# The key mask of a cross attention: from a TensorE product into VectorE's pass for the maximum

## The chip, the cores and the metric

One core of a Trainium2 chip runs the whole program. The metric is the device time of one execution in microseconds. Five engines work side by side and meet at semaphores: TensorE (PE in the profile; PEld is its weight load), VectorE (DVE), ScalarE (ACT), GpSimd (POOL) and SyncE (SP), which starts the DMAs. SBUF is the working memory; PSUM, in eight banks, is what TensorE writes its products to.

## What is computed

Two layers of cross attention and mixture of experts over x of 4 x 256 x 256. The change lies in the second layer's cross attention: 16 query heads of 128, 8 key heads, 256 keys per batch element, and a mask over the keys.

```python
scores = jnp.einsum('bhtd,bhsd->bhts', q, k) / scale
mask = vision_mask[:, None, None, :]
scores = jnp.where(mask, scores, -jnp.inf)
attn = jax.nn.softmax(scores, axis=-1)
attn = jnp.nan_to_num(attn, nan=0.0)
out = jnp.einsum('bhts,bhsd->bhtd', attn, v)
out = out.transpose(0, 2, 1, 3).reshape(B, T_text, N_HEADS * HEAD_DIM)
return out @ Wo
```

## The kernel before

The program is written out by hand, stage by stage; in each stage every engine has its own list of instructions, and a wait on a semaphore stands before an instruction where it needs another engine's work. The stage of the change is `masked_cross_attention` (lines 1519 to 1861).

In its set-up the key weights are folded into the query weights and the output weights into the value weights, so that the keys and values are the context itself. Numbers of fp32 precision are carried as a rounded part and a rest: `split_matmul` (line 99) makes three products out of one (part by part, part by rest, rest by part), and all of them have line 104 in the profile. ScalarE writes the rounded part from PSUM, VectorE then subtracts it from PSUM and writes the rest.

The main loop goes over 64 units: 4 batch elements, 8 key heads each, two tiles of 128 query rows. A unit has the scores of two query heads, 128 rows by 2 x 256 keys, one PSUM bank; there are two such banks, taken in turn. Two units with one key head are a pair. Each engine runs a loop over steps s, and each kind of work lags behind by a fixed number of steps:

- TensorE, step s: on even s the queries of a later pair (12 products, `project_q`); the scores of unit s (line 1648: one bf16 product of 512 columns puts the mask, 0 or -1e30 per key, into the bank through `row0`, a matrix whose first row is ones; then six products of 256 columns add to it); the transposes of unit s-5 (line 1665); on even s the product with the values (six of 512 columns), on odd s the output projection (12 products). The scores of unit u wait until the exponentials of unit u-2 have left the bank. The value products wait for the rests of the transposed probabilities and for VectorE's line 1830.
- VectorE, step s: the negated maximum of unit s over both heads in one instruction (line 1809); the reciprocal of unit s-1's sums (1813); on odd s the rest of the queries (1818); the rest of the transposed probabilities of unit s-5 (1823); on odd s the rest of the attention output (1830). At the end of a batch element come the residual add and the next layer norm.
- ScalarE, step s: two exponentials of unit s from PSUM, one per head, with the negated maximum as bias and the sum as accumulator (line 1737), into a slot of `prob` (six slots); then the rounded parts for 1818, 1823 and 1830 (lines 1742, 1749, 1754).
- GpSimd scales the probabilities by the reciprocal sums (line 1858), in place.

So VectorE's maximum is followed by ScalarE's exponentials and copies, and these by VectorE's subtractions, in the order of both lists.

Of the kernel before, what the change touches and what calls it, by code (L numbers as in the profile page):

```python
# [19 lines left out]
BF16 = mybir.dt.bfloat16  # L20
U8 = mybir.dt.uint8
U32 = mybir.dt.uint32
ACT = mybir.ActivationFunctionType
ALU = mybir.AluOpType
AX = mybir.AxisListType

P = 128
BATCH, SEQ, DIM, CTX = 4, 256, 256, 128
# [4 lines left out]
BANK = 512  # L33
EPS = 1e-5
NEG = -1e30


A_HEADS, A_HD = 32, 8
# [22 lines left out]
def shape_constants():  # L61

    parts = {}
    parts["ident"] = np.eye(P)
    parts["causal"] = np.where(np.arange(P)[None, :] > np.arange(P)[:, None], NEG, 0.0)
    half = A_HD // 4
# [32 lines left out]
def split_matmul(pe, out, lhsT, rhs, start, stop):  # L99


    terms = ((0, 0), (0, 1), (1, 0))
    for n, (a, b) in enumerate(terms):
        mm = pe.matmul(out, lhsT[a], rhs[b], start=start and n == 0, stop=stop and n == len(terms) - 1)  # L104
    return mm
# [1413 lines left out]
def masked_cross_attention(nc, m, d):  # L1519
# [4 lines left out]
    GQ = D_HEADS // D_KV  # L1524
    SCALE = float(1.0 / np.float32(np.sqrt(D_HD)))
    NB = len(D_SCORE_BANKS)
    PSLOTS = 6
# [3 lines left out]
    PER_BATCH = D_KV * TPB  # L1531
    with ExitStack() as stack:
        t = Memory(nc, stack)
        qT = [t.sb("d_q_or_o", [P, D_HEADS, SEQ], F32R)]
        prob = t.sb("d_prob", [P, PSLOTS, GQ, SEQ])
        qT.append(t.sb("d_q_or_o_rest", [P, D_HEADS, SEQ], F32R))
        ln = Norm(t, "d_ln", TILES)
        mask8 = t.sb("d_mask8", [P, BATCH, SEQ], U8)
        mask = t.sb("d_mask", [P, BATCH, SEQ])
        mask_bf = t.sb("d_mask_bf", [P, BATCH, SEQ], BF16)  # L1540
        zero_bf = t.sb("d_zero_bf", [P, P], BF16)
        some = t.sb("d_some", [P, BATCH])
        ctx = t.sb("d_ctx", [P, TILES, CTX])
        h = m.inner
        hT = t.sb("d_hT", [P, 2, KD, TOK], F32R)
        to_q = t.sb("d_to_q", [P, 2, KD, D_HEADS, CTX], F32R)
        to_out = t.sb("d_to_out", [P, 2, D_HEADS, DIM], F32R)
        keys = t.sb("d_keys", [P, 2, 2, SEQ], F32R)
        vals = t.sb("d_vals", [P, 2, 2, TPB, CTX], F32R)
        wqT = m.wq[:].rearrange("p a n -> p (a n)").rearrange("p (h n) -> p h n", n=DIM)  # L1550
        wkT, wvT = (w[:].rearrange("p a n -> p (a n)").rearrange("p (j n) -> p j n", n=CTX) for w in (m.wk, m.wv))
        nmax, total, inv = (t.sb("d_" + s, [P, UNITS, GQ]) for s in ("nmax", "total", "inv"))
        probT = t.sb("d_probT", [P, 3, 2, TPB, GQ, SEQ], F32R)
        (s_mask, s_mask_bf, s_some, s_zero, s_w_ps, s_w, s_w_rest, s_hT_ps, s_hT, s_hT_rest, s_vals, s_c, s_c_rest, s_q_ps, s_q,
         s_q_rest, s_score, s_nmax, s_exp, s_inv, s_prob, s_probT_ps, s_probT, s_probT_rest, s_pv, s_o, s_o_rest, s_y, s_x) = (
            t.sem("d_" + s) for s in (
                "mask_in", "mask_bf", "some", "zero", "w_ps", "w", "w_rest", "hT_ps", "hT", "hT_rest", "vals", "c", "c_rest", "q_ps",
                "q", "q_rest", "score", "nmax", "exp", "inv", "prob", "probT_ps", "probT", "probT_rest", "pv", "o", "o_rest", "y", "x"))
        ps = m.ps
        TRANS, VALS, QS, Y = (2, 3), 4, (5, 6), 7  # L1560
# [2 lines left out]
        def score(u):  # L1563

            return ps[:, D_SCORE_BANKS[u % NB], :]

        def at_pair(s, lag):

            j, r = divmod(s - lag, TPB)
            return j if r == 0 and 0 <= j < PAIRS else None  # L1570
# [6 lines left out]
        def folded(n):  # L1577

            if n < D_KV:
                return [to_out[:, r, GQ * n:GQ * n + GQ, :].rearrange("p a n -> p (a n)") for r in range(2)]  # L1580
            k, g = divmod(n - D_KV, 4)
            return [to_q[:, r, k, 4 * g:4 * g + 4, :].rearrange("p a n -> p (a n)") for r in range(2)]
# [5 lines left out]
        with nc.Block() as block:  # L1588
# [11 lines left out]
            def _(pe):  # L1600
                ident = const(m, "ident")
                pe.wait_ge(m.s_d_weights, 64)
                for n in range(D_KV + FOLDS):
                    if n >= 8:
                        pe.wait_ge(s_w_rest, n - 7)
                    if n < D_KV:
                        mm = pe.matmul(ps[:, n % 8, :], wvT[:, n, :], m.wo[:, GQ * n:GQ * n + GQ, :].rearrange("p a n -> p (a n)"),
                                       start=True, stop=True)
# [30 lines left out]
                def scores(u):  # L1639

                    j, i = divmod(u, TPB)
                    b = j // D_KV
                    if u >= NB:
                        pe.wait_ge(s_exp, 2 * (u - NB + 1))
                    else:
                        pe.wait_ge(s_mask_bf, 2)
                        pe.wait_ge(s_hT_rest, TILES // 2)
                    pe.matmul(score(u).rearrange("p (a n) -> p a n", a=GQ), m.row0[:, :],
                              mask_bf[:, b:b + 1, :].to_broadcast([P, GQ, SEQ]), start=True, stop=False)
                    pe.wait_ge(s_q_rest, j + 1)  # L1650
                    pe.wait_ge(s_c_rest, b + 1)
                    for a in range(GQ):
                        mm = split_matmul(pe, score(u)[:, a * SEQ:(a + 1) * SEQ],
                                          [q[:, j % D_KV * GQ + a, i * P:(i + 1) * P] for q in qT],
                                          [keys[:, b % 2, r, :] for r in range(2)], False, a == GQ - 1)
                    mm.then_inc(s_score, 1)

                def turn(u):
# [55 lines left out]
            @block.scalar  # L1714
            def _(act):
                for n in range(D_KV + FOLDS):
                    act.wait_ge(s_w_ps, n + 1)
                    act.activation(folded(n)[0], ps[:, n % 8, :], ACT.Copy, scale=1.0 if n < D_KV else SCALE).then_inc(s_w, 1)
                for g in range(TILES // 2):
                    act.wait_ge(s_hT_ps, g + 1)  # L1720
                    act.activation(hT[:, 0, :, 2 * g * P:(2 * g + 2) * P], ps[:, g, :].rearrange("p (k n) -> p k n", k=KD), ACT.Copy)\
                       .then_inc(s_hT, 1)

                def context(b):

                    act.activation(keys[:, b % 2, 0, :], m.ctxT[:, b * SEQ:(b + 1) * SEQ], ACT.Copy)
                    act.wait_ge(s_vals, b + 1)
                    act.activation(vals[:, b % 2, 0, :, :], ctx[:, b * TPB:(b + 1) * TPB, :], ACT.Copy).then_inc(s_c, 1)

                context(0)  # L1730
                for s in range(FIRST, END):
                    if 0 <= s < UNITS:
                        act.wait_ge(s_nmax, s + 1)
                        if s >= PSLOTS:
                            act.wait_ge(s_probT_ps, s - PSLOTS + 1)
                        for a in range(GQ):
                            act.activation(prob[:, s % PSLOTS, a, :], score(s)[:, a * SEQ:(a + 1) * SEQ], ACT.Exp,  # L1737
                                           bias=nmax[:, s, a:a + 1], accum_out=total[:, s, a:a + 1]).then_inc(s_exp, 1)
                    j = at_pair(s, AT_Q_OUT)
                    if j is not None:  # L1740
                        act.wait_ge(s_q_ps, j + 1)
                        act.activation(of_pair(j)[0], ps[:, QS[j % 2], :], ACT.Copy).then_inc(s_q, 1)
                    u = s - AT_TURN
                    if 0 <= u < UNITS:
                        j, i = divmod(u, TPB)
                        act.wait_ge(s_probT_ps, u + 1)
                        if j >= 3 and i == 0:
                            act.wait_ge(s_pv, j - 2)
                        act.activation(probT[:, j % 3, 0, :, :, i * P:(i + 1) * P],
                                       ps[:, TRANS[u % 2], :].rearrange("p (k a n) -> p k a n", k=TPB, a=GQ), ACT.Copy).then_inc(s_probT, 1)  # L1750
                    j = at_pair(s, AT_O_OUT)
                    if j is not None:
                        act.wait_ge(s_pv, j + 1)
                        act.activation(of_pair(j)[0], ps[:, VALS, :], ACT.Copy).then_inc(s_o, 1)
                    b, r = divmod(s + 5, PER_BATCH)
                    if r == 0 and 1 <= b < BATCH:
                        context(b)

            @block.vector
            def _(dve):  # L1760

                layernorm_variance(dve, ln, lambda i: m.x[:, i, :], 0)
                dve.wait_ge(s_mask, 16)
                dve.tensor_copy(mask[:, :, :], mask8[:, :, :]).then_inc(s_mask_bf, 1)
                dve.wait_ge(s_mask_bf, 1)
                dve.tensor_scalar(mask_bf[:, :, :], mask[:, :, :], -1.0, -NEG, ALU.add, ALU.mult).then_inc(s_mask_bf, 1)
                dve.tensor_reduce(some[:, :], mask[:, :, :], AX.X, ALU.max).then_inc(s_some, 1)
                dve.memset(zero_bf[:, :], 0.0).then_inc(s_zero, 1)

# [36 lines left out]
                for s in range(FIRST, END + 1):  # L1806
                    if 0 <= s < UNITS:
                        dve.wait_ge(s_score, s + 1)
                        dve.tensor_reduce(nmax[:, s, :], score(s).rearrange("p (a n) -> p a n", a=GQ), AX.X, ALU.max,  # L1809
                                          negate=True).then_inc(s_nmax, 1)  # L1810
                    if 0 <= s - 1 < UNITS:
                        dve.wait_ge(s_exp, 2 * s)
                        dve.reciprocal(inv[:, s - 1, :], total[:, s - 1, :]).then_inc(s_inv, 1)  # L1813
# [5 lines left out]
                    u = s - AT_TURN  # L1819
# [11 lines left out]
                    b, r = divmod(s + 6, PER_BATCH)  # L1831
                    if r == 0 and 1 <= b < BATCH:
                        context(b)
                    b, r = divmod(s + 4, PER_BATCH)
# [3 lines left out]
                    if j is not None and j % D_KV == D_KV - 1:  # L1838
                        b = j // D_KV
# [3 lines left out]
                    b = ended(s, AT_VARIANCE)  # L1843
# [3 lines left out]
                    b = ended(s, AT_RESULT)  # L1847
# [466 lines left out]
```

## Time and profile before

| | us |
|---|---|
| median of three runs | 1378.56 (1376.52 to 1378.83) |
| the profiled execution | 1378.11, span 1376.3 |
| scores of the 64 units, first to last start | 906.14 to 1127.56 |
| TensorE busy in the span | 1273.0 (92%) |
| VectorE, ScalarE, GpSimd busy | 714.1, 659.0, 532.6 |

All times of the trace count from the start of the span. Busy time of TensorE is that of its instructions' rows, whose ends are modelled, so a product's row is longer than the time for which it holds the array; what a product holds is read from the distance of starts. The granted clock is given as a share of 2.4 GHz.

### The profile page before, as it was taken

What the parts mean: (1) busy time and instruction counts of PE and PEld (TensorE: products, weight loads), DVE (VectorE), ACT (ScalarE), POOL (GpSimd) and SP (SyncE); (2) the same over time, 40 slices, a digit from 0 to 9 for tenths busy, and PEclk for the clock granted to TensorE, in tenths of its full rate; (3) what the DMA queues carried; (4) which work ended last, traced back from release to release, by engine and by line L of the source; (5) the groups of instructions that cost most, each with busy time, mean ns of one, the idle gap of its engine ahead of it and who ended that gap; (6) DMA issues with size and microseconds to landing.
All of it is one profiled execution on the core that took longest, in us unless ns stands there. A gap on an engine that the chain in (4) does not pass through costs nothing. (4 is left out here: it accounts for less than half of the span.)

```text
span 1376.3 us, 22701 instructions
## 1 busy us (share of the span) xinstructions
PE 1273.0 (92%) x8184; PEld 1017.5 (74%) x8184; DVE 714.1 (52%) x1609; ACT 659.0 (48%) x1668; POOL 532.6 (39%) x505
## 2 busy tenths in 40 slices
PE   5899987899999999978999999998999988999998
PEld 4666654667677676668888888788888877878885
DVE  5477634555656645354333333665566554633336
ACT  3776643555555555533443443365555553334333
POOL 3411005444534544324555555122322221455546
PEclk9999997899999999989999999999999998999999
DMA  7011101000000000051111110000000001333432
GB/s 234 20 36 32 31 9 47 1 1 1 1 2 1 1 1 1 1 176 47 46 46 46 46 53 16 20 2 1 1 1 1 1 1 58 104 107 111 120 88 92
DMA packets 43328, 55.22 MB, mean 40 GB/s; under 512 B 6593, under 2 KB 36033, under 8 KB 42977
## 3 DMA queue, kind: packets, MB, share of 16 engines
q1 hardware_dynamic: 43232, 53.97, 13.1%
q8 instruction: 58, 0.95, 0.3%
q14 instruction: 38, 0.30, 0.1%
HBM read 48.58 MB, written 1.18 MB: 36 GB/s over the span
## 5 line engine op out<-in xcount | busy, mean ns | idle before, releaser
L104 PE MATMUL ps<-c_hT,c_w_parts 128*128 128x512 f32 x768 | 181.8, 393 | 0.6 <-DVEq L1436 0.6
L104 PEld LDWEIGHTS ps<-c_hT,c_w_parts 128*128 128x128 f32 x768 | 143.6, 190 | 29.1 <-issue 0.7
L104 PE MATMUL ps<-e_hT,e_up 128*128 128x512 f32 x576 | 141.1, 398 | 0.1
L1492 POOL TENSOR_TENSOR c_act<-c_hidden,c_act 128x512 fp32r<-128x512 f32 x64 | 81.6, 1297 | 132.1 <-ACT c_act L1392 132.1
L1858 POOL TENSOR_TENSOR d_prob<-d_prob,d_inv 128x512 f32<-128x512 f32 x64 | 66.6, 1041 | 166.4 <-DVE d_inv L1813 166.1
L104 PEld LDWEIGHTS ps<-e_hT,e_up 128*128 128x128 f32 x576 | 110.0, 191 | 25.1 <-DVE e_hidden L2101 0.5
L1226 POOL TENSOR_TENSOR b_prob<-b_prob,b_inv 128x256 f32<-128x256 f32 (+1 forms) x128 | 103.4, 828 | 57.1 <-DVE b_inv L1095 57.0
L1174 ACT ACTIVATE b_prob<-ps,b_nmax 128x128 f32<-128x128 f32 (+1 forms) x256 | 105.0, 421 | 15.8 <-DVE b_nmax L1100 14.9
L1737 ACT ACTIVATE d_prob<-ps,d_nmax 128x256 f32<-128x256 f32 x128 | 59.5, 470 | 101.7 <-DVE d_nmax L1809 101.7
L1163 ACT ACTIVATE b_probT<-ps 128x512 f32<-128x512 f32 x64 | 38.2, 597 | 140.8 <-PE ps L973 140.8
L1389 ACT ACTIVATE c_sil<-ps 128x512 f32<-128x512 f32 x64 | 38.3, 598 | 136.2 <-PE ps L104 136.2
L696 DVE TENSOR_REDUCE a_nmax<-ps 128x2 fp32r<-128x512 f32 x128 | 81.5, 685 | 42.1 <-PE ps L583 41.9
L104 PEld LDWEIGHTS ps<-c_w_parts,c_act 128*128 128x128 f32 x768 | 96.3, 191 | 8.5 <-DVE c_gate L1259 5.0
L104 PE MATMUL ps<-c_w_parts,c_act 128*128 128x256 f32 x768 | 97.3, 282 | 5.6 <-DVE c_gate L1259 4.6
L1432 DVE TENSOR_TENSOR c_hidden<-c_sil,ps 128x512 f32<-128x512 f32 x64 | 43.9, 688 | 111.5 <-ACT c_sil L1389 111.3
L1100 DVE TENSOR_REDUCE b_nmax<-ps 128x2 f32<-128x256 f32 (+1 forms) x128 | 65.2, 550 | 62.0 <-PE ps L960 61.6
L2215 POOL TENSOR_TENSOR e_act<-e_gated,e_act 128x512 fp32r<-128x512 f32 x48 | 66.3, 1392 | 68.7 <-ACT e_act L2047 68.7
L721 ACT ACTIVATE a_prob<-ps 128x512 f32<-128x512 f32 x128 | 73.3, 606 | 36.8 <-PE ps L572 36.8
L956 PE MATMUL ps<-b_kT,b_qT 64*128 64x128 f32 (+1 forms) x768 | 76.4, 305 | 14.4 <-ACT b_prob L1174 14.4
L2101 DVE TENSOR_TENSOR e_hidden<-e_sil,ps 128x512 f32<-128x512 f32 x48 | 33.0, 687 | 103.2 <-ACT e_sil L2041 103.1
L1467 DVE SCALAR_TENSOR_TENSOR x<-ps,c_gate,x 128x256 f32<-128x256 f32 x128 | 53.1, 477 | 56.5 <-PE ps L104 56.5
L956 PEld LDWEIGHTS ps<-b_kT,b_qT 64*128 64x128 f32 x768 | 54.1, 189 | 37.6 <-ACT b_prob L1174 21.8
(330 smaller groups left out, 2887.4 us busy)
## 6 DMA issues: line engine op xcount, KB each, us to landing
c_w<-in_L_ffn_w SPq DMA_DIRECT2D x48, 256.0 KB, 3.1
e_raw<-in_e_blocks SPq DMA_DIRECT2D x24, 384.0 KB, 3.3
e_spread<-e_weights SPq DMA_DIRECT2D x16, 384.0 KB, 4.4
a_kz<-a_kT SPq DMA_DIRECT2D x128, 32.0 KB, 1.8
e_spread<-e_weights SPq DMA_DIRECT2D x16, 256.0 KB, 4.1
wq<-in_L_ffn_wq SPq DMA_DIRECT2D x1, 2048.0 KB, 11.5
wo<-in_L_ffn_wo SPq DMA_DIRECT2D x1, 2048.0 KB, 16.7
wq<-in_L_xattn_Wq SPq DMA_DIRECT2D x1, 2048.0 KB, 11.4
```

What stands on the lines that cost most here:

```text
L104: mm = pe.matmul(out, lhsT[a], rhs[b], start=start and n == 0, stop=stop and n == len(terms) - 1)
L696: dve.tensor_reduce(places[:, 2 * pair:2 * pair + 2, MAXROW], ps[:, s % BANKS, :].rearrange("p (c n) -> p c n", c=2), AX.X, ALU.max, negat ...
L721: act.activation(prob[:, h % PSLOTS, :], ps[:, BANKS + h % BANKS, :], ACT.Exp).then_inc(s_exp, 1)
L956: pe.matmul(score(j, i)[:, a, :], qT[lo:lo + B_HD, n % 2, q_part, r, i * P:(i + 1) * P], kT[lo:lo + B_HD, b % 2, k_part, c, 0:(i + 1) * P] ...
L1100: dve.tensor_reduce(nmax[:, TPB * j + i, :], score(j, i), AX.X, ALU.max, negate=True).then_inc(s_nmax, 1)
L1174: act.activation(prob[:, u % PSLOTS, a, 0:keys], score(j, i)[:, a, :], ACT.Exp, bias=nmax[:, u, a:a + 1], accum_out=total[:, u, a:a + 1]). ...
L1226: pool.tensor_tensor(p, p, inv[:, u, :].unsqueeze(2).to_broadcast([P, 2, keys]), ALU.mult).then_inc(s_prob, 1)
L1467: dve.scalar_tensor_tensor(out=x, in0=ps[:, 4 + n % 2 * 2 + i // 2, i % 2 * DIM:(i % 2 + 1) * DIM], scalar=g, in1=x, op0=ALU.mult, op1=ALU ...
L1492: pool.tensor_tensor(act_in[:, n % 2, 1, a, :], hidden[:, n % 2, a, :], act_in[:, n % 2, 0, a, :].bitcast(F32), ALU.subtract).then_inc(s_a ...
L1737: act.activation(prob[:, s % PSLOTS, a, :], score(s)[:, a * SEQ:(a + 1) * SEQ], ACT.Exp, bias=nmax[:, s, a:a + 1], accum_out=total[:, s, a ...
L1858: pool.tensor_tensor(p, p, inv[:, u, :].unsqueeze(2).to_broadcast([P, GQ, SEQ]), ALU.mult).then_inc(s_prob, 1)
L2215: pool.tensor_tensor(act_in[:, n % ACTS, 1, :], gated[:, n % GATED, :], act_in[:, n % ACTS, 0, :].bitcast(F32), ALU.subtract).then_inc(s_a ...
```

## The change

The product with the mask goes; the scores' first product starts the bank. The mask is kept as fp32 numbers of 0 or -1e30 (`away`). VectorE makes two passes per unit, one per head: each adds `away` to the scores in PSUM, negates, writes the result to the unit's slot of `prob` in SBUF, and keeps the minimum, which is the negated maximum. ScalarE takes the exponential from that slot and in place, with scale -1; the first exponential waits for the first pass and the second for the second. The wait for a free slot of `prob` (the transposes of unit s-6) moves from ScalarE to VectorE. TensorE's wait for a free bank is now for the minima of unit u-2.

```diff
-        mask_bf = t.sb("d_mask_bf", [P, BATCH, SEQ], BF16)
+        away = t.sb("d_away", [P, BATCH, SEQ])
...
                     if u >= NB:
-                        pe.wait_ge(s_exp, 2 * (u - NB + 1))
+                        pe.wait_ge(s_nmax, GQ * (u - NB + 1))
                     else:
-                        pe.wait_ge(s_mask_bf, 2)
                         pe.wait_ge(s_hT_rest, TILES // 2)
-                    pe.matmul(score(u).rearrange("p (a n) -> p a n", a=GQ), m.row0[:, :],
-                              mask_bf[:, b:b + 1, :].to_broadcast([P, GQ, SEQ]), start=True, stop=False)
...
-                                          [keys[:, b % 2, r, :] for r in range(2)], False, a == GQ - 1)
+                                          [keys[:, b % 2, r, :] for r in range(2)], True, True)
...
-                        act.wait_ge(s_nmax, s + 1)
-                        if s >= PSLOTS:
-                            act.wait_ge(s_probT_ps, s - PSLOTS + 1)
                         for a in range(GQ):
-                            act.activation(prob[:, s % PSLOTS, a, :], score(s)[:, a * SEQ:(a + 1) * SEQ], ACT.Exp,
+                            act.wait_ge(s_nmax, GQ * s + a + 1)
+                            act.activation(prob[:, s % PSLOTS, a, :], prob[:, s % PSLOTS, a, :], ACT.Exp, scale=-1.0,
                                            bias=nmax[:, s, a:a + 1], accum_out=total[:, s, a:a + 1]).then_inc(s_exp, 1)
...
                         dve.wait_ge(s_score, s + 1)
-                        dve.tensor_reduce(nmax[:, s, :], score(s).rearrange("p (a n) -> p a n", a=GQ), AX.X, ALU.max,
-                                          negate=True).then_inc(s_nmax, 1)
+                        if s >= PSLOTS:
+                            dve.wait_ge(s_probT_ps, s - PSLOTS + 1)
+                        if s == 0:
+                            dve.wait_ge(s_away, 2)
+                        for a in range(GQ):
+                            dve.tensor_tensor_reduce(out=prob[:, s % PSLOTS, a, :], in0=score(s)[:, a * SEQ:(a + 1) * SEQ],
+                                                     in1=away[:, s // PER_BATCH, :], scale=-1.0, scalar=FLT_MAX, op0=ALU.add,
+                                                     op1=ALU.min, accum_out=nmax[:, s, a:a + 1]).then_inc(s_nmax, 1)
```

## Rows read from the trace of the kernel before

**Rows 1.** The page's first part: busy us, share of the span, instructions.
```profile
PE 1273.0 (92%) x8184; PEld 1017.5 (74%) x8184; DVE 714.1 (52%) x1609; ACT 659.0 (48%) x1668; POOL 532.6 (39%) x505
```
**Rows 2.** Window of the scores: length, then PE, PEld, DVE, ACT, POOL, clock, DMA, GB/s.
```profile
906.14:1127.56 221.42, 207.98 (x1507) 189.17 (x1506) 128.04 (x282) 121.71 (x374) 66.41 (x65) 0.99 0.00 1
```
**Rows 3.** Windows of line 1648, the mask product, alone: length, PE, PEld, clock, DMA.
```profile
954.92:990.02 35.10, 3.90 (x10) 0.95 (x11) 1.00 0.01 1
1021.60:1049.68 28.08, 3.12 (x8) 0.76 (x9) 1.00 0.00 1
1081.24:1109.32 28.08, 3.12 (x8) 0.76 (x9) 1.00 0.00 1
```
**Rows 4.** Timeline of TensorE in one even pair: start us, length us, instruction, idle before.
```profile
968.96 0.39 PE L1648 MATMUL ps<-d_mask_bf,row 128*128 128x512 bf16 x1
...
969.43 0.28 PE L104 MATMUL ps<-d_keys,d_q_or_o_rest 128*128 128x256 f32 x1
...
969.78 0.28 PE L104 MATMUL ps<-d_keys,d_q_or_o_rest 128*128 128x256 f32 x1
...
971.74 0.39 PE L1648 MATMUL ps<-d_mask_bf,row 128*128 128x512 bf16 x1
...
975.98 0.39 PE L1648 MATMUL ps<-d_mask_bf,row 128*128 128x512 bf16 x1
```
**Rows 5.** Timeline of VectorE in the same pair.
```profile
970.10 0.69 DVE L1809 TENSOR_REDUCE d_nmax<-ps 128x2 f32<-128x512 f32 x1
...
972.37 0.69 DVE L1823 TENSOR_TENSOR d_probT<-ps,d_probT 128x512 fp32r<-128x512 f32 x1 [1.50 <-ACT d_probT L1749]
972.98 0.68 DVE L1809 TENSOR_REDUCE d_nmax<-ps 128x2 f32<-128x512 f32 x1
```
**Rows 6.** Timeline of ScalarE in the same pair.
```profile
970.83 0.47 ACT L1737 ACTIVATE d_prob<-ps,d_nmax 128x256 f32<-128x256 f32 x1 [1.68 <-DVE d_nmax L1809]
971.20 0.19 ACT L1737 ACTIVATION_READ_ACCUMULATOR d_prob<-ps,d_nmax 128x1 f32 x1
...
971.74 0.59 ACT L1749 ACTIVATE d_probT<-ps 128x512 fp32r<-128x512 f32 x1
```
**Rows 7.** Timeline early in the stage, VectorE's maxima and TensorE's value products.
```profile
925.57 0.68 DVE L1809 TENSOR_REDUCE d_nmax<-ps 128x2 f32<-128x512 f32 x1
...
928.43 0.68 DVE L1809 TENSOR_REDUCE d_nmax<-ps 128x2 f32<-128x512 f32 x1
...
932.49 0.68 DVE L1809 TENSOR_REDUCE d_nmax<-ps 128x2 f32<-128x512 f32 x1
...
932.72 1.63 PE L104 MATMUL ps<-d_probT,d_vals 128*128 128x512 f32 x6 [3.43 <-DVE d_q_or_o_rest L1830]
```
**Rows 8.** Groups by line and form, the stage: busy us, mean ns, idle before.
```profile
L1809 DVE TENSOR_REDUCE d_nmax<-ps 128x2 f32<-128x512 f32 x64 | 43.7, 684 | 3.3 <-PE ps L104 3.1
...
L1648 PE MATMUL ps<-d_mask_bf,row 128*128 128x512 bf16 x64 | 25.1, 393 | 0.0
...
L1813 DVE RECIPROCAL d_inv<-d_total 128x2 f32<-128x2 f32 x64 | 9.9, 155 | 1.0 <-ACT d_prob L1737 0.9
```
**Rows 9.** Groups by line and form, VectorE in the whole span.
```profile
L1467 DVE SCALAR_TENSOR_TENSOR x<-ps,c_gate,x 128x256 f32<-128x256 f32 x128 | 53.1, 477 | 56.5 <-PE ps L104 56.5
...
L1061 DVE TENSOR_TENSOR b_mul<-ps,consts 128x256 f32<-128x256 f32 x76 | 28.3, 413 | 0.0
```
**Rows 10.** Groups by line and form, ScalarE in the whole span.
```profile
L1392 ACT ACTIVATE c_act<-c_hidden 128x512 fp32r<-128x512 f32 x64 | 40.2, 628 | 12.2 <-DVE c_hidden L1432 12.2
L1749 ACT ACTIVATE d_probT<-ps 128x512 fp32r<-128x512 f32 x64 | 38.4, 599 | 5.8 <-PE ps L1665 5.8
...
L1184 ACT ACTIVATE b_oT<-ps 128x256 f32<-128x256 f32 x64 | 25.4, 397 | 2.5 <-PE ps L988 2.5
...
L1726 ACT ACTIVATE d_keys<-ctxT 128x256 fp32r<-128x256 f32 x4 | 1.8, 444 | 0.0
```
**Rows 11.** Window of 40 us inside the stage, columns as in Rows 2.
```profile
1000.00:1040.00 40.00, 38.06 (x278) 34.53 (x277) 23.30 (x53) 21.44 (x65) 12.13 (x12) 1.00 0.01 1
```

More of the change, by code:

```diff
@@ L35 @@
 NEG = -1e30
+FLT_MAX = float(np.finfo(np.float32).max)
 A_HEADS, A_HD = 32, 8
@@ L1553, in masked_cross_attention @@
         probT = t.sb("d_probT", [P, 3, 2, TPB, GQ, SEQ], F32R)
-        (s_mask, s_mask_bf, s_some, s_zero, s_w_ps, s_w, s_w_rest, s_hT_ps, s_hT, s_hT_rest, s_vals, s_c, s_c_rest, s_q_ps, s_q,
+        (s_mask, s_away, s_some, s_zero, s_w_ps, s_w, s_w_rest, s_hT_ps, s_hT, s_hT_rest, s_vals, s_c, s_c_rest, s_q_ps, s_q,
          s_q_rest, s_score, s_nmax, s_exp, s_inv, s_prob, s_probT_ps, s_probT, s_probT_rest, s_pv, s_o, s_o_rest, s_y, s_x) = (
             t.sem("d_" + s) for s in (
-                "mask_in", "mask_bf", "some", "zero", "w_ps", "w", "w_rest", "hT_ps", "hT", "hT_rest", "vals", "c", "c_rest", "q_ps",
+                "mask_in", "away", "some", "zero", "w_ps", "w", "w_rest", "hT_ps", "hT", "hT_rest", "vals", "c", "c_rest", "q_ps",
                 "q", "q_rest", "score", "nmax", "exp", "inv", "prob", "probT_ps", "probT", "probT_rest", "pv", "o", "o_rest", "y", "x"))
@@ L1763, in _ @@
                 dve.wait_ge(s_mask, 16)
-                dve.tensor_copy(mask[:, :, :], mask8[:, :, :]).then_inc(s_mask_bf, 1)
-                dve.wait_ge(s_mask_bf, 1)
-                dve.tensor_scalar(mask_bf[:, :, :], mask[:, :, :], -1.0, -NEG, ALU.add, ALU.mult).then_inc(s_mask_bf, 1)
+                dve.tensor_copy(mask[:, :, :], mask8[:, :, :]).then_inc(s_away, 1)
+                dve.wait_ge(s_away, 1)
+                dve.tensor_scalar(away[:, :, :], mask[:, :, :], -1.0, -NEG, ALU.add, ALU.mult).then_inc(s_away, 1)
                 dve.tensor_reduce(some[:, :], mask[:, :, :], AX.X, ALU.max).then_inc(s_some, 1)
```

## The prediction

> **What bounds the kernel now.** I went from the page to the stage, and from the stage to one pair of its units. The page's first part says that TensorE is busy 92% of the span [rows 1], but that is an average over stages. The edit lies in the masked cross attention, whose 64 units of scores run from 906.14 to 1127.56 us, 221.4 us in which TensorE is busy 208.0 and VectorE 128.0 at a granted clock of 0.99 [rows 2]. So at first sight TensorE sets the pace, and a product taken from it comes back whole. The timeline says more. In three stretches with 10, 8 and 8 mask products, 26 in 91.26 us, the pace is 7.02 us for two units, 3.51 each [rows 3], and there TensorE goes without a gap: mask products at 968.96, 971.74 and 975.98, one pair in 7.02 [rows 4].
>
> In the same pair VectorE and ScalarE pass the work to and fro. VectorE's maximum starts at 970.10; ScalarE's first exponential follows at 970.83, its next work (the copy of transposed probabilities) at 971.74; VectorE subtracts from that copy at 972.37 and takes its next maximum at 972.98 [rows 5, 6]. Each hop waits for the other engine, so neither is busy much, and yet this is a closed loop. How fast it goes by itself is seen early in the stage, where the maxima follow each other at 925.57, 928.43 and 932.49, while TensorE has waited 3.43 us for VectorE's remainder of line 1830 before its value products at 932.72 [rows 7]. That is 2.86 + 4.06 = 6.92 us per pair. **So there are two bounds, 7.02 and 6.92, a tenth apart.** Time taken off TensorE alone is worth 0.10 us per pair; the rest depends on what the edit does to the loop.
>
> **The change part by part.**
>
> *Mask product off TensorE.* From the mask product's start (968.96) to the third of the six score products (969.43) are 0.47 us [rows 4]. The third and the sixth (969.78) are 0.35 us apart, 0.117 per product of 256 columns, so the mask product holds 0.47 - 2 x 0.117 = 0.235 us, not the 0.39 of its row [rows 8], as products are pipelined. 64 times 0.235 is 15.0 us; the pair would need 7.02 - 0.47 = 6.55 us on TensorE.
>
> *One maximum over 128x512 becomes two passes over 128x256 with an accumulator, writing SBUF.* No such instruction is in the trace. The maximum takes 0.684 us [rows 8]. A plain tensor-tensor of 128x256 from PSUM takes 0.413 us [rows 9]. ScalarE's exponentials show what an accumulator costs there: a second instruction of 0.19 us, which starts 0.37 us after the start of an exponential of 0.47 us and so ends 0.09 us after it [rows 6]. I take L, the time from the pass's start to its minimum, as 0.413 + 0.09 = 0.50 us. Bounds: 0.41 (the accumulator costs nothing) and, at two cycles per element, 0.84: 0.68 for 256 elements plus 0.155 for a small instruction by the reciprocal's row [rows 8]. I stay near the lower end because the nearest rows with two inputs, one in PSUM, run a 128x256 scalar-tensor-tensor in 0.477 us, per-partition scalar included [rows 9]. For T, from the start of the first pass to that of the second, I take 0.33 us (0.60 for 512 elements, from the subtraction at 972.37 to the maximum at 972.98 [rows 5], less the 0.27 between the rows of 512 and of 256 elements, 0.684 and 0.413) plus 0.07 for the accumulator's instruction: 0.40.
>
> *Exponentials read SBUF.* ScalarE copies 128x512 from SBUF in 0.628 us and from PSUM in 0.599 [rows 10], 0.03 more; for 128x256 it is 0.444 against 0.397, 0.05 more. I take 0.05 each: 0.91 us for both [rows 6] becomes 1.01.
>
> *The loop's new step.* Before, from the maximum's start to ScalarE's next work: 971.74 - 970.10 = 1.64 us. After: 0.50 + 0.04 (hand-over, 970.79 to 970.83) + 1.01 = 1.55. The second exponential needs the second minimum at T + L + 0.04 = 0.94, and ScalarE is free for it at 0.54 + 0.505 = 1.04, so the second pass is hidden. **The loop's step is 0.09 us shorter.**
>
> *Sum.* 63 steps lie between the 64 maxima. In 26 of them TensorE sets the pace and the loop has 0.05 per step in hand: each gains 0.05 + 0.09 = 0.14, under TensorE's limit of 0.235. Of the other 37 I leave six out, in which the pipeline fills; 31 follow the loop and gain 0.09. 26 x 0.14 + 31 x 0.09 = 3.6 + 2.8 = 6.4 us. The profiled execution took 1378.11 us (span 1376.3); the median of the three runs is 1378.56. 1378.1 - 6.4 = **1371.7 us**.
>
> *Edits at nothing.* The wait for the probability slot moves from ScalarE to VectorE; behind it stand the reciprocal and three subtractions, for which POOL and TensorE wait. TensorE transposes unit u-6 before it computes the scores of unit u, and VectorE waits for those anyway; without that cover it would wait for TensorE at every step, at TensorE's pace of 6.55 / 2 = 3.28 us. The reciprocal comes 2T - 0.60 = 0.2 us later, and POOL's scaling with it; its result is transposed four steps later. TensorE's bank is free after the minima and not after the exponentials, but it waits for neither now. The mask as fp32 is one pass in the set-up.
>
> **The rivals.**
>
> *TensorE stays the bound* (chance 0.05): the loop shrinks by more than TensorE can use. With L at 0.41 and exponentials at 0.97 the step is 1.42, 0.22 shorter: 26 x 0.235 + 31 x 0.22 = 12.9 us, 1365 us. For it: nothing in the trace forces the accumulator to cost time. Against it: ScalarE's does.
>
> *No change* (0.24): the accumulator is read only after the pass has ended, L = T = 0.413 + 0.155 = 0.57. The second exponential then starts at 0.57 + 0.57 + 0.04 = 1.18 and ScalarE's next work at 1.69, 0.045 later than now: 26 x 0.005 - 31 x 0.045 = -1.3, 1379.4 us. The case covers 1375.5 to 1381. What TensorE saves becomes waiting for VectorE. Next to this stands a rule of the Trainium skill, "Perfetto Trace Analysis", section "Optimizing Scalar/DVE Operations": a VectorE instruction has an overhead of about 125 ns on PSUM, twice its 60 ns on SBUF, and two passes pay it twice. The spacing of 0.60 us is 0.06 over twice the 0.27 of 256 elements [rows 5, 8, 9], half the page's; by the page's figure L would be 0.56, T 0.46, the step 0.03 shorter and the estimate 26 x 0.08 + 31 x 0.03 = 3 us, 1375 us.
>
> *Slower: the pass runs at half rate* (0.26). Place: the start of every step of the loop. At 0.60 us spacing and L = 0.60 + 0.155 = 0.755, T = 0.67, the second exponential waits until 1.465, ScalarE's next work until 1.97, 0.33 late: 26 x 0.28 + 31 x 0.33 = 17.5 us, **1395.6 us**; at L = T = 0.84 it is 0.575 late, 31.5 us, 1410 us. The point from which it decides: where L + T is over 1.095, the second exponential comes late enough to make the step longer than now by the excess; at 1.17 the excess of 0.07 costs 26 x 0.02 + 31 x 0.07 = 2.7 us, 0.2%. For it: the instruction has two streams, a running minimum and an output, which no row shows together. Against it: the 0.477 us above. A rule speaks for it: the Trainium skill, "Vector Engine (DVE) Microarchitecture Reference", section "Points that are easy to get wrong", says that the scalar-tensor-tensor shape with two SBUF sources that are not bf16 runs at half throughput, since no read port is left for the accumulator. Here one source is in PSUM, and no row has two SBUF sources with an accumulator.
>
> **How the numbers follow.** The forecast (1368 to 1375.5) has 0.45. About 0.2% (2.8 us) is what a measurement of this kernel can tell from no change. Faster: 0.45 + 0.05 = 0.50. Same 0.24. Slower 0.26. The range goes from the TensorE-bound case, 1365, up into the half-rate case, to 1396, with some 0.14 left above and a few hundredths below. The forecast's own range is 1368 to 1375.5; what lies outside it is mostly slower.
>
> **What the changed profile would show.** The mask product's row of 64 is gone, and 64 units take some 215 us. The passes: 128 rows of about 0.41 us and a reading of the accumulator 0.09 us behind; two minima of one unit 0.40 apart. The exponentials at about 0.50 to 0.52 us. The pace in the even stretches 6.74 us per pair, with VectorE's maxima and not TensorE's products without a gap: TensorE waits for line 1830's remainder up to 0.2 us per pair. Waits of that size leave the clock alone: the window from 1000 to 1040 us holds 1.9 us without a busy TensorE and has a granted clock of 1.00 [rows 11]. The forecast falls if L + T passes 1.17, if the exponentials from SBUF cost over 0.1 more, or if the second exponential waits for its minimum.

## The result, and the profile after the change

The changed kernel takes 1365.19 us (median of 4 runs, 1364.53 to 1366.12) against 1377.64 for the kernel before in the same session: the ratio is 0.991, with a 95% interval of 0.9893 to 0.9927. That is 12.4 us faster, where 6.4 were forecast. The direction was right and the gain came out about twice as large as the sum said. The profiled execution took 1366.12 us.

The first part of the page after the change (engine, busy us, share of the span, instructions), to be held against [rows 1]:

```profile
span 1364.2 us, 22764 instructions
...
PE 1260.3 (92%) x8120; PEld 1013.2 (74%) x8120; DVE 720.0 (53%) x1801; ACT 663.7 (49%) x1668; POOL 532.0 (39%) x505
```

TensorE has 64 products fewer, VectorE 192 instructions more: one maximum per unit became two passes and two readings of the accumulator. TensorE's share of 92% is unchanged, so the average again says nothing about what was won.

The groups of the stage by line and form after the change (instruction and count, then busy us and mean ns, then idle time before and its releaser), answering to [rows 8, 10]:

```profile
L1733 ACT ACTIVATE d_prob<-d_prob,d_nmax 128x256 f32<-128x256 f32 x128 | 64.1, 502 | 86.3 <-DVE d_nmax L1810 86.3
...
L1810 DVE CUSTOM_DVE_ANT_0 d_prob<-ps,d_away 128x256 f32<-128x256 f32 x128 | 48.8, 420 | 3.8 <-PE ps L105 3.8
...
L1745 ACT ACTIVATE d_probT<-ps 128x512 fp32r<-128x512 f32 x64 | 37.1, 580 | 5.8 <-PE ps L1663 5.8
...
L1810 DVE DVE_READ_ACCUMULATOR2_ANT d_nmax<- 128x1 f32 x128 | 10.8, 84 | 0.0
```

The new pass takes 0.42 us and the reading of its accumulator 0.084. The exponentials from SBUF take 0.502, and the copy behind them 0.580 instead of 0.599.

VectorE and ScalarE in one step after the change, two timelines (start us, length us, instruction, idle before), answering to [rows 5, 6]:

```profile
974.86 0.42 DVE L1810 CUSTOM_DVE_ANT_0 d_prob<-ps,d_away 128x256 f32<-128x256 f32 x1
975.21 0.09 DVE L1810 DVE_READ_ACCUMULATOR2_ANT d_nmax<- 128x1 f32 x1
975.21 0.42 DVE L1810 CUSTOM_DVE_ANT_0 d_prob<-ps,d_away 128x256 f32<-128x256 f32 x1
975.56 0.09 DVE L1810 DVE_READ_ACCUMULATOR2_ANT d_nmax<- 128x1 f32 x1
...
976.94 0.69 DVE L1825 TENSOR_TENSOR d_probT<-ps,d_probT 128x512 fp32r<-128x512 f32 x1 [1.22 <-ACT d_probT L1745]
977.55 0.41 DVE L1810 CUSTOM_DVE_ANT_0 d_prob<-ps,d_away 128x256 f32<-128x256 f32 x1
...
981.48 0.42 DVE L1810 CUSTOM_DVE_ANT_0 d_prob<-ps,d_away 128x256 f32<-128x256 f32 x1
```

```profile
975.33 0.51 ACT L1733 ACTIVATE d_prob<-d_prob,d_nmax 128x256 f32<-128x256 f32 x1 [1.34 <-DVE d_nmax L1810]
...
975.84 0.49 ACT L1733 ACTIVATE d_prob<-d_prob,d_nmax 128x256 f32<-128x256 f32 x1
...
976.34 0.58 ACT L1745 ACTIVATE d_probT<-ps 128x512 fp32r<-128x512 f32 x1
```

Here the surprise is to be seen. The reading of the accumulator starts at 975.21, together with the second pass, and ends at 975.30, only 0.02 us behind the end of the first pass (975.28). By the means of the passes it is 0.01: they follow each other at 0.345 us, and 0.345 + 0.084 = 0.43 us from a pass's start to its minimum, where the pass itself takes 0.42. ScalarE starts at 975.33. From the pass (974.86) to ScalarE's next work (976.34) are 1.48 us, against 1.64 before [rows 5, 6]. From that copy to VectorE's subtraction are 0.60 (976.34 to 976.94), against 0.63. A whole step, 974.86 to 977.55, takes 2.69 us instead of 2.88 (970.10 to 972.98, [rows 5]), and a pair, 974.86 to 981.48, 6.62 instead of 7.02.

The stage from the first maximum to the start of the last, before and after the change (columns as in [rows 2]):

```profile
907.27:1129.37 222.10, 208.66 (x1513) 189.90 (x1513) 129.29 (x286) 121.81 (x373) 66.58 (x65) 0.99 0.00 1
```

```profile
907.46:1118.91 211.45, 196.65 (x1451) 185.47 (x1450) 134.59 (x475) 126.06 (x373) 66.50 (x65) 0.98 0.00 1
```

The stage is 10.65 us shorter. TensorE is busy 12.0 us less, and its idle time (length less busy) went from 13.4 to 14.8. The other 1.5 us of the 12.1 between the two spans lie outside this window, 1.6 of it behind the last maximum; that stretch differs from 244.2 to 247.2 us among the profiles of this study, whether its kernel touches it or not, and I lay nothing of it to the change.

Who sets the pace after the change is seen from a window of five pairs of the even stretch, and from VectorE's first passes early in the stage, where TensorE waits:

```profile
955.10:988.06 32.96, 32.96 (x252) 31.64 (x251) 20.73 (x70) 20.62 (x60) 10.40 (x10) 1.00 0.01 1
```

```profile
924.99 0.42 DVE L1810 CUSTOM_DVE_ANT_0 d_prob<-ps,d_away 128x256 f32<-128x256 f32 x1
...
931.53 0.42 DVE L1810 CUSTOM_DVE_ANT_0 d_prob<-ps,d_away 128x256 f32<-128x256 f32 x1
...
935.98 0.42 DVE L1810 CUSTOM_DVE_ANT_0 d_prob<-ps,d_away 128x256 f32<-128x256 f32 x1 [1.43 <-PE ps L105]
```

The loop by itself now takes 6.54 us per pair (924.99 to 931.53). The five pairs take 6.59 each, and TensorE has no gap in them; 6.58 is what its products need per pair, as the kernel with the copies first shows below. So in the even stretches TensorE sets the pace again.

### The profile page after: what moved, and what is told of

It is laid out like the page before. It is cut to its first block and busy times, and to the rows that moved or that the text cites. A ratio compares the mean times of both kernels' runs of the same rounds, so it can differ in the third digit from the quotient of the medians.

```text
span 1364.2 us, 22764 instructions
## 1 busy us (share of the span) xinstructions
PE 1260.3 (92%) x8120; PEld 1013.2 (74%) x8120; DVE 720.0 (53%) x1801; ACT 663.7 (49%) x1668; POOL 532.0 (39%) x505
## 5 line engine op out<-in xcount | busy, mean ns | idle before, releaser
L1733 ACT ACTIVATE d_prob<-d_prob,d_nmax 128x256 f32<-128x256 f32 x128 | 64.1, 502 | 86.3 <-DVE d_nmax L1810 86.3
L957 PEld LDWEIGHTS ps<-b_kT,b_qT 64*128 64x128 f32 x768 | 54.1, 189 | 37.6 <-ACT b_prob L1175 21.9
```

The costliest lines, as they stand in the source:

```text
L957: pe.matmul(score(j, i)[:, a, :], qT[lo:lo + B_HD, n % 2, q_part, r, i * P:(i + 1) * P], kT[lo:lo + B_HD, b % 2, k_part, c, 0:(i + 1) * P] ...
L1733: act.activation(prob[:, s % PSLOTS, a, :], prob[:, s % PSLOTS, a, :], ACT.Exp, scale=-1.0, bias=nmax[:, s, a:a + 1], accum_out=total[:, s ...
```

## The experiments

The ratio of each experiment is to the kernel before, run beside it. Every window shown with an experiment runs from the first maximum to the start of the last.

**One part alone: the product goes, the loop stays.** To the kernel before:

```diff
-                    pe.matmul(score(u).rearrange("p (a n) -> p a n", a=GQ), m.row0[:, :],
-                              mask_bf[:, b:b + 1, :].to_broadcast([P, GQ, SEQ]), start=True, stop=False)
...
-                                          [keys[:, b % 2, r, :] for r in range(2)], False, a == GQ - 1)
+                                          [keys[:, b % 2, r, :] for r in range(2)], True, True)
```

> The kernel before without the product of the mask: TensorE's part of the change alone; VectorE's one maximum and ScalarE's exponentials from PSUM stay. The key mask is not applied. Theory of two bounds (TensorE 7.02 us per pair of units, the loop of VectorE and ScalarE 6.92): TensorE falls to 6.55, the loop keeps 6.92, so 0.05 us in each of 26 steps is all there is to gain, 1.3 us, about 1376. Rival, TensorE alone sets the pace: 0.235 us in those 26 steps at least, 6 us, and up to 64 times that, 15 us: 1363 to 1371.5.

Measured: 1375.28 us, ratio 0.9982 (0.9971 to 0.9993). Its window, and its waits from 903 to 1137 us (engine and line that wait, for whom, us in total, times, longest):

```profile
906.71:1128.69 221.98, 202.40 (x1444) 187.24 (x1443) 128.12 (x285) 121.80 (x373) 66.52 (x65) 0.97 0.00 1
```

```profile
ACT d_prob L1735 <- DVE d_nmax L1807: 101.4, 61, 3.1
...
PE ps L104 <- DVE d_q_or_o_rest L1828: 15.2, 10, 3.4
```

One pair of an even stretch, VectorE's maxima:

```profile
965.49 0.68 DVE L1807 TENSOR_REDUCE d_nmax<-ps 128x2 f32<-128x512 f32 x1
...
972.41 0.68 DVE L1807 TENSOR_REDUCE d_nmax<-ps 128x2 f32<-128x512 f32 x1
```

This kernel leaves the key mask out. 64 products are gone and the stage of the profiled execution is as long as before, 221.98 us. TensorE's idle time grew by 6.1 us (13.4 to 19.6). The maxima now follow each other at 6.92 us per pair in the even stretches too, the loop's bound. The stage's clock of 0.97 in place of 0.99 comes from three stretches within or behind TensorE's longest waits, 13.6 us together at a granted clock of 0.50 (3.4 us in the kernel before), so this one trace shows less of the gain than the times do. Taken alone, TensorE's time is worth 2.5 us (1.0 to 4.0).

**The other part alone: the loop changes, the product stays.** To the changed kernel, with the bf16 mask made again in the set-up, so that the mask is added twice:

```diff
+                    pe.matmul(score(u).rearrange("p (a n) -> p a n", a=GQ), m.row0[:, :],
+                              mask_bf[:, b:b + 1, :].to_broadcast([P, GQ, SEQ]), start=True, stop=False)
...
-                                          [keys[:, b % 2, r, :] for r in range(2)], True, True)
+                                          [keys[:, b % 2, r, :] for r in range(2)], False, a == GQ - 1)
```

> The changed kernel with the product of the mask put back ahead of the scores (the mask is added twice): VectorE's and ScalarE's part of the change alone. Theory of two bounds: in 26 steps TensorE keeps 7.02 us per pair and nothing is gained; in the 31 that follow the loop each gains what the changed trace shows for a step, 0.19 us: 5.9 us, about 1371.7. The two parts alone then give 7 us, the whole change 12.4: the rest belongs to neither alone. Rival, only the product counts: no change, 1377.6.

Measured: 1375.41 us, ratio 0.9993 (0.9984 to 1.0002), which lies between the two expectations. Its window, and the first passes of three units in VectorE's timeline:

```profile
908.16:1125.59 217.43, 208.03 (x1512) 189.27 (x1512) 136.62 (x474) 125.99 (x373) 66.51 (x65) 0.99 0.00 1
```

```profile
962.41 0.42 DVE L1815 CUSTOM_DVE_ANT_0 d_prob<-ps,d_away 128x256 f32<-128x256 f32 x1 [0.28 <-PE ps L105]
...
965.19 0.42 DVE L1815 CUSTOM_DVE_ANT_0 d_prob<-ps,d_away 128x256 f32<-128x256 f32 x1
...
969.43 0.42 DVE L1815 CUSTOM_DVE_ANT_0 d_prob<-ps,d_away 128x256 f32<-128x256 f32 x1 [0.28 <-PE ps L105]
```

The pair from 962.41 to 969.43 takes 7.02 us, and VectorE now waits 0.28 us for TensorE: there the product sets the pace again, and the quicker loop only waits. Elsewhere the loop is quicker, and the profiled stage is 4.7 us shorter; the medians show less of it, and their interval includes no change. The two parts alone are worth 2.5 and 1.0 us, together 12.4. The two bounds lie next to each other, so a gain against one pays little until the other is lower too.

**The early start of the first exponential.** Both exponentials wait for the second minimum:

```diff
+                        act.wait_ge(s_nmax, GQ * s + GQ)
                         for a in range(GQ):
-                            act.wait_ge(s_nmax, GQ * s + a + 1)
```

> The changed kernel, but both exponentials wait for the second minimum: the head start of the first exponential is taken away, and no instruction is added. Theory of two bounds: ScalarE starts 0.35 us later in each step (the distance of the two passes), the loop's step grows from 3.27 to 3.62 us and sets the pace everywhere: 26 x 0.31 + 31 x 0.35 = 19 us on 1365, 1384, slower than the kernel before. Rival, TensorE sets the pace: 3.28 us a step stays, 1365 to 1366.

Measured: 1386.28 us, ratio 1.0063 (1.0047 to 1.0078). One step of it on VectorE and on ScalarE:

```profile
971.80 0.42 DVE L1810 CUSTOM_DVE_ANT_0 d_prob<-ps,d_away 128x256 f32<-128x256 f32 x1
...
974.82 0.41 DVE L1810 CUSTOM_DVE_ANT_0 d_prob<-ps,d_away 128x256 f32<-128x256 f32 x1
```

```profile
972.60 0.51 ACT L1733 ACTIVATE d_prob<-d_prob,d_nmax 128x256 f32<-128x256 f32 x1 [1.67 <-DVE d_nmax L1810]
...
973.60 0.58 ACT L1745 ACTIVATE d_probT<-ps 128x512 fp32r<-128x512 f32 x1
```

The exponentials start 0.80 us after the first pass instead of 0.47, the step is 3.02 us instead of 2.69, and the whole is slower than before. The wait between the passes is worth 1.0063 / 0.991 = 1.0154, some 21 us. The Trainium skill, "Perfetto Trace Analysis", section "Optimizing Scalar/DVE Operations", says that where ScalarE or VectorE are not saturated but cause bubbles on other engines, breaking an instruction up may let work complete sooner; this run agrees, since VectorE is busy 53% of the span and the split with its own wait is what makes the change a gain.

**The exponentials from PSUM.** The pass writes back to PSUM and the exponentials read there, behind both minima. TensorE's wait for the bank is for the exponentials again, and the wait for a slot is back on ScalarE:

```diff
-                            dve.tensor_tensor_reduce(out=prob[:, s % PSLOTS, a, :], in0=score(s)[:, a * SEQ:(a + 1) * SEQ],
+                            dve.tensor_tensor_reduce(out=score(s)[:, a * SEQ:(a + 1) * SEQ], in0=score(s)[:, a * SEQ:(a + 1) * SEQ],
...
-                            act.activation(prob[:, s % PSLOTS, a, :], prob[:, s % PSLOTS, a, :], ACT.Exp, scale=-1.0,
+                            act.activation(prob[:, s % PSLOTS, a, :], score(s)[:, a * SEQ:(a + 1) * SEQ], ACT.Exp, scale=-1.0,
```

> The changed kernel with the passes writing the masked scores back to their PSUM bank, and the exponentials reading PSUM, as before the change, both after the second minimum, since the two engines share the bank. No mask product. Theory of two bounds: the minimum comes after 0.345 + 0.43 = 0.775 us, the exponentials take 0.91 in place of 1.00, the step is 1.73 against 1.64 in the kernel before: 26 x 0.04 + 31 x 0.09 = 4 us slower than before, about 1381; 3 to 5 us faster than the same with SBUF and one wait. Rival, TensorE sets the pace: 1365.

Measured: 1387.26 us, ratio 1.0077 (1.0061 to 1.0092), a miss of 6 us: it is no faster than the kernel with SBUF and one wait, where 3 to 5 us had been expected. Its groups by line and form, 903 to 1137 us, and one step on VectorE and on ScalarE:

```profile
L1735 ACT ACTIVATE d_prob<-ps,d_nmax 128x256 f32<-128x256 f32 x124 | 57.6, 470 | 109.9 <-DVE d_nmax L1810 106.7 <-PE ps L1663 3.2
...
L1810 DVE CUSTOM_DVE_ANT_0 ps<-ps,d_away 128x256 f32<-128x256 f32 x126 | 50.7, 445 | 2.0 <-PE ps L105 2.0
...
L1747 ACT ACTIVATE d_probT<-ps 128x512 fp32r<-128x512 f32 x57 | 34.2, 599 | 0.0
...
L1810 DVE DVE_READ_ACCUMULATOR2_ANT d_nmax<- 128x1 f32 x126 | 17.9, 142 | 0.0
```

```profile
971.29 0.42 DVE L1810 CUSTOM_DVE_ANT_0 ps<-ps,d_away 128x256 f32<-128x256 f32 x1
```

```profile
972.25 0.47 ACT L1735 ACTIVATE d_prob<-ps,d_nmax 128x256 f32<-128x256 f32 x1 [1.82 <-DVE d_nmax L1810]
...
973.17 0.59 ACT L1747 ACTIVATE d_probT<-ps 128x512 fp32r<-128x512 f32 x1
```

The exponentials are back at 0.470 us, and both take 0.92 us (972.25 to 973.17) instead of 1.01, so 0.03 of each row and 0.05 of each spacing is the price of reading SBUF. But a pass that writes to PSUM takes 0.445 us in the mean and its accumulator's reading 0.142, not 0.084: the expectation had carried the price of SBUF over. The first exponential starts 0.96 us after the first pass, where the expectation's terms give 0.82 (0.775 and the hand-over); 0.14 us in each of the 57 steps that the sums count is 8 us, more than the miss. That the reading is cheap goes with the output in SBUF.

**The forecast's own loop.** A copy of 64 columns on VectorE ahead of the passes puts back about what the accumulator had been thought to cost:

```diff
+                        dve.tensor_copy(spare[:, s % 8, :], away[:, 0, 0:64])
                         for a in range(GQ):
```

> The changed kernel with one more VectorE copy of 128x64 ahead of the first pass of each unit; its spacing is some 0.13 us (256 elements are 0.33 apart, 0.27 of it for elements). It puts back what the forecast had counted too much for the accumulator, and a little more. Theory of two bounds: the loop's step goes from 3.27 to 3.40 us, TensorE's stays 3.28: 26 x 0.12 + 31 x 0.13 = 7 us, about 1372, which is where the forecast lay. Rival, TensorE sets the pace and the loop has slack: under 2 us, 1365 to 1367.

Measured: 1371.19 us, ratio 0.9965 (0.9953 to 0.9977). Its window, and VectorE over one pair:

```profile
906.54:1123.79 217.25, 200.79 (x1443) 186.60 (x1443) 140.23 (x538) 126.34 (x373) 66.60 (x65) 0.97 0.00 1
```

```profile
968.55 0.42 DVE L1812 CUSTOM_DVE_ANT_0 d_prob<-ps,d_away 128x256 f32<-128x256 f32 x1
...
971.24 0.18 DVE L1810 COPY d_spare<-d_away 128x64 f32<-128x64 f32 x1
971.34 0.42 DVE L1812 CUSTOM_DVE_ANT_0 d_prob<-ps,d_away 128x256 f32<-128x256 f32 x1
...
975.32 0.42 DVE L1812 CUSTOM_DVE_ANT_0 d_prob<-ps,d_away 128x256 f32<-128x256 f32 x1
```

The copy holds VectorE 0.10 us per unit (971.24 to 971.34), and 64 times 0.10 is 6.4 us; the median is 6.0 us above the changed kernel's, and 7.6 us by the two ratios to the kernel before (0.9965 and 0.991). So the time of the forecast comes out within 2 us, and a pair takes 6.77 us (968.55 to 975.32), where 6.74 were forecast. The sum's form stands, and the gap lay in the step's own length.

**The loop cut.** If VectorE and ScalarE bound each other, another order of ScalarE's list should free both. In each of its steps the exponentials move behind the copies; first in the changed kernel, then in the kernel before:

```diff
                 for s in range(FIRST, END):
-                    if 0 <= s < UNITS:
-                        for a in range(GQ):
-                            act.wait_ge(s_nmax, GQ * s + a + 1)
...
                         act.activation(of_pair(j)[0], ps[:, VALS, :], ACT.Copy).then_inc(s_o, 1)
+                    if 0 <= s < UNITS:
+                        for a in range(GQ):
+                            act.wait_ge(s_nmax, GQ * s + a + 1)
```

> The changed kernel with ScalarE's list of a step in another order: the copies for queries, transposed probabilities and output first, the exponentials last. No instruction is added or taken away. Theory of two bounds: VectorE's subtractions then no longer wait for the exponentials, the loop is cut, and TensorE's pace of 6.55 us per pair holds also where a batch element ends: of the 13.6 us that TensorE waits for line 1832 most goes, 6 to 11 us, 1354 to 1359. Rival, the order of the list costs nothing as TensorE sets the pace: 1365.

> The kernel before with ScalarE's list in that other order and no other edit. Theory of two bounds: the loop is cut here too, TensorE keeps 7.02 us per pair with the mask product, and most of the 12.8 us that it waits for line 1830 goes: 6 to 11 us, 1367 to 1372. Then the order is worth about as much to either kernel, and what is left between the two is the product, 0.235 us times 64, 15 us at most. Rival: no change, 1377.6.

Measured: the changed kernel with this order 1343.19 us, ratio 0.9756 (0.9743 to 0.977); the kernel before with it 1357.99 us, ratio 0.9868 (0.9853 to 0.9883). Their windows, in this order, then the waits and two first passes of the first:

```profile
905.99:1095.58 189.59, 189.59 (x1444) 181.88 (x1443) 136.36 (x474) 126.34 (x373) 66.64 (x65) 1.00 0.01 1
```

```profile
908.19:1111.67 203.48, 203.48 (x1507) 187.65 (x1507) 130.76 (x285) 121.82 (x373) 66.59 (x65) 1.00 0.00 1
```

```profile
ACT d_probT L1740 <- PE ps L1663: 66.6, 60, 2.0
DVE d_prob L1810 <- PE ps L105: 46.2, 43, 1.6
```

```profile
966.21 0.42 DVE L1810 CUSTOM_DVE_ANT_0 d_prob<-ps,d_away 128x256 f32<-128x256 f32 x1 [0.79 <-PE ps L105]
...
972.79 0.42 DVE L1810 CUSTOM_DVE_ANT_0 d_prob<-ps,d_away 128x256 f32<-128x256 f32 x1 [0.79 <-PE ps L105]
```

TensorE has no idle time left in either stage, and ScalarE and VectorE now wait mostly for it; VectorE still waits for ScalarE's copies, 0.3 us at most at a time, and ScalarE for a minimum in four steps. A pair takes 6.58 us with the product gone (966.21 to 972.79) and 7.02 with it. The two kernels differ by 14.8 us and their stages by 13.9, and 64 x 0.235 = 15.0 was the forecast's figure for all mask products: with the loop cut, the product is worth what it holds. The version with both is the fastest of all, 33 us under the kernel before. Both gains are larger than expected: beside the even stretches the early units and the ends of the batches came to TensorE's pace too (at a batch's end, from maximum to maximum, 3.55 and 5.45 us in the changed kernel, 2.64 and 4.15 in this one). Of the 21.9 us between the stage of the changed kernel and this one, 14.8 are TensorE's idle time and 7.1 its busy time (196.65 to 189.59), for the same products at a granted clock of 1.00 in place of 0.98 (a few records are missing from each trace); the last section tells what such busy time is made of.

**Two sources in SBUF.** Four spare passes in the set-up, with both inputs in SBUF:

```diff
+                for n in range(4):
+                    dve.tensor_tensor_reduce(out=spare[:, n, :], in0=mask[:, n, :], in1=away[:, n, :], scale=-1.0, scalar=FLT_MAX,
+                                             op0=ALU.add, op1=ALU.min, accum_out=least[:, n:n + 1])
```

> The changed kernel with four more passes of the same kind and size in the set-up of the stage, both sources in SBUF and fp32, results unused: the price of such a pass by itself. If two fp32 sources in SBUF run at half rate, one takes about 0.68 us and the next starts 0.61 later; if not, 0.42 and 0.34 as with one source in PSUM. The time of the kernel is not at issue; it grows by at most 2 us.

Measured: VectorE's timeline in the set-up:

```profile
887.17 0.36 DVE L1769 CUSTOM_DVE_ANT_0 d_spare<-d_mask,d_away 128x256 f32<-128x256 f32 x1
...
887.46 0.42 DVE L1769 CUSTOM_DVE_ANT_0 d_spare<-d_mask,d_away 128x256 f32<-128x256 f32 x1
...
887.80 0.42 DVE L1769 CUSTOM_DVE_ANT_0 d_spare<-d_mask,d_away 128x256 f32<-128x256 f32 x1
...
888.15 0.42 DVE L1769 CUSTOM_DVE_ANT_0 d_spare<-d_mask,d_away 128x256 f32<-128x256 f32 x1
```

The last three take 0.42 us each and follow each other at 0.345, as with one source in PSUM; the first takes 0.36. The rule of half throughput that stood behind the slower rival does not show here: the Trainium skill, "Vector Engine (DVE) Microarchitecture Reference", section "Points that are easy to get wrong", speaks of a scalar-tensor-tensor shape with two SBUF sources that are not bf16, and this instruction with two fp32 sources runs as fast as the one with a PSUM source. Whether this pass is of that shape, no row says; for this pass the measurement decides.

## Why the prediction was right in direction and half in size

- *Two bounds, 7.02 and 6.92 us.* Shown. Without the product the pair takes 6.92 us, with the product and the new loop 7.02.
- *0.235 us of TensorE per mask product.* Shown where TensorE alone sets the pace: 14.8 / 64 = 0.231 by the times, half of 7.02 less 6.58 = 0.22 by the pairs.
- *L, from the pass's start to its minimum, 0.50 us.* **This is the step that failed.** It was 0.413 for the pass plus 0.09 for an accumulator that is read behind the pass's end, as on ScalarE. Measured: 0.43. The reading starts 0.07 us before the end of the pass's own row and sticks out by 0.01. The forecast took the nearest row, and that row was of another engine; its lower bound of 0.41 was nearly the truth.
- *T, from pass to pass, 0.40 us.* Measured 0.345; it cost nothing either way, as the second pass is hidden: the second exponential (975.84) starts 0.19 us after the second minimum (975.65).
- *Both exponentials 1.01 us.* Measured 975.33 to 976.34, 1.01.
- *The loop's step 0.09 us shorter.* Measured 0.16 from the pass to ScalarE's next work, 0.07 of it above the forecast through L. Another 0.03 came from the copy behind it, a term that the sum did not have. Together 0.19 per step: half of 6.92 less 6.54.
- *Who sets the pace in the even stretches.* The forecast had the loop at 6.74 us per pair there, above TensorE's 6.55. With the loop at 6.54, TensorE sets the pace at 6.59 without a gap. This follows from the same miss: the step got shorter than TensorE can use.
- *The sum.* With the measured terms, 26 steps that gained 0.21 (half of 7.02 less 6.59) and 31 that gained 0.19 make 5.5 + 5.9 = 11.4 us, where the stage shows 10.65. One step makes up about the difference: from 931.53 to 935.98 are 4.45 us, where the kernel before took 3.62 for it (932.49 [rows 7] to 936.11). TensorE waits 3.24 us there in the changed kernel, and its granted clock is 0.50, the lower of its two levels (1.2 GHz), from 931 to 937.5; in the kernel before it is so only from 934 to 937:

```profile
931.50:937.50 6.00, 5.74 (x20) 5.06 (x21) 2.69 (x13) 2.63 (x10) 1.62 (x2) 0.50 0.01 3
```

The sum had no term for the clock; the window it was judged by [rows 11] has no wait as long. Its form holds otherwise, and putting 0.10 us back into each step brought the forecast's time back.
- *Marks in the profile.* The product's row is gone, the 128 passes take 0.42, the exponentials 0.50. The accumulator's mark (0.09 behind the pass), the spacing of the two minima (0.40), the pace of 6.74 with VectorE setting it, and the stage of some 215 us (211.45) missed. TensorE's wait for the remainder stayed, 12.8 us in the trace before and 13.6 after, but early in the stage and around the ends of the batch elements, not in the even stretches.
- *Edits at nothing.* The slot's wait, now on VectorE, shows no idle time: the passes' 3.8 us are all put down to TensorE's scores. The later reciprocal had no effect that I could find.
- *The rivals.* TensorE staying the bound (chance 0.05) had 1365 us, and that time came out. Its picture holds in the 26 steps of the even stretches, where the loop shrank by more than TensorE can use; elsewhere the loop still sets the pace, and TensorE waits 14.8 us in the stage. Its terms were partly others: L was 0.43 and not 0.41, the exponentials 1.01 and not 0.97, and the copy made up part of the rest. No change needed L = T = 0.57 and the half rate a spacing of 0.60; the spacing is 0.345, with one source in PSUM and with both in SBUF. (The half rate's second sum is 0.01 short: 1.72 + 0.505 - 1.64 is 0.585 late, not 0.575, which makes 32.0 us of its 31.5.) Half of the chance stood on prices of one unseen instruction that could have been weighed better: for the pass and the spacing the nearest VectorE rows had given 0.41 and 0.33.

## What to carry to other kernels

Where two bounds lie a tenth of a microsecond apart, cost a change against both: the parts paid 2.5 and 1.0 us alone and 12.4 together. When two lightly used engines hand work to and fro, look at the order of one engine's own list before paying for cheaper instructions: moving the exponentials behind the copies was worth 22 us and cost no instruction. For an instruction that the trace does not show, take its price from rows of the same engine, and let an analogy with another engine widen the range but not set the value.

## What was not expected of the hardware

- VectorE's reading of an accumulator takes 0.084 us behind a pass that writes SBUF and 0.142 behind one that writes PSUM; in the first case it delays the minimum by 0.01 us only.
- ScalarE's copy of 128x512 from PSUM takes 0.580 us behind exponentials that read SBUF and 0.599 in the two kernels whose exponentials, just ahead of it, read PSUM (the kernel before, and the one whose passes write PSUM). In the kernel with the other order, where the copy comes ahead of them, its rows show 0.60 again. Why is open; no run set out to separate it.
- The same 1444 products of the stage keep TensorE busy 202.40 us at a clock of 0.97 with 19.6 us of gaps (the kernel without the product), and 189.59 at 1.00 with none (the copies first). Two things make up the 12.8 us, both estimates from the rows. In three stretches (930.4 to 937.2, 1066.8 to 1070.2, 1124.8 to 1128.2), within or behind waits of 3.43, 2.29 and 2.51 us, the granted clock is 0.50; half of TensorE's busy time in them is 6.0 us. One of them:

```profile
1067.20:1070.00 2.80, 2.80 (x11) 2.43 (x10) 1.33 (x3) 1.36 (x5) 1.01 (x1) 0.50 0.00 0
```

The other is that the last row before a gap counts whole. The row of four transposes is 0.60 us long, though without a gap the next product starts 0.36 behind them (966.01 and 966.37 with the copies first); 26 of the 31 gaps lie behind such a row, and 5 behind a row of 0.28 that holds 0.12: 26 x 0.24 + 5 x 0.16 = 7.0 us. So busy time that falls when gaps go is in part the end of rows, and the gaps were longer than they look.
